# An LSTM with attention in its gaps on one core: scores spread over the steps, dummies taken out, a smaller first load, one product for the reciprocals

### What does this kernel compute?

```python
def step(carry, xp_t):                      # xp = x @ Wx + b
    h_bar = xp_t + prev_h @ Wh
    i, f, o = sigmoid(h_bar[:, 0:H]), sigmoid(h_bar[:, H:2*H]), sigmoid(h_bar[:, 2*H:3*H])
    g = tanh(h_bar[:, 3*H:])
    next_c = f * prev_c + i * g
    next_h = o * tanh(next_c)
...
x = x + lstm(x)
k, v = concat([k_img, k_word]), concat([v_img, v_word])
scores = where(causal, q @ k.T / sqrt(16), -10000.0) + mask
x = x + softmax(scores) @ v @ c_proj_w + c_proj_b
```

### Which lines change?

Rounded scores are issued one head to a step for B >= 4 (second half in steps 6 to 9, B = 4 in steps 3 to 6). Dummies go: for B > 4 those of step 9 and at L555, for B = 4 those of steps 3 and 5, and everywhere that of step 14 where the first output product of a batch entry is made (n = 1 and 5). ScalarE's queue loads 16 steps of x first instead of 64 third; the next load of x begins at step 16 and is issued ahead of the bias, and TensorE waits for it in step 0 instead of step 8. In the last part one product with the 128x128 selector gives every row its head's denominator, VectorE takes 128 columns of reciprocals, and the four spreading products go.

```diff
+            sp.dma_start(xT[:, :, STEPS:MORE_X, :], x_t[:, :, STEPS:MORE_X, :]).then_inc(loaded_x, 16)
             sp.dma_start(bx, b_x.partition_broadcast(P)).then_inc(loaded_bias, 16)
-            sp.dma_start(xT[:, :, XCH:MORE_X, :], x_t[:, :, XCH:MORE_X, :]).then_inc(loaded_x, 16)
...
+                first_product = n % TILES == 1
...
                     if B > CHUNK:
-                        return int(st in (9, 10, 11, 14))
-                    return int(st in (0, 3, 5, 8, 9, 12, 14))
+                        return int(st in (10, 11) or st == 14 and not first_product)
+                    if B == CHUNK:
+                        return int(st in (0, 8, 9, 12) or st == 14 and not first_product)
+                    return int(st in (0, 3, 5, 8, 9, 12) or st == 14 and not first_product)
...
-                            if n == 0 and i == PIECES:
+                            if n == 0 and i == 0:
                                 pe.wait_ge(loaded_x, 16 * 2)
...
                             scores_for_max(0, {3: (0, 1), 4: (2,), 5: (3,)}.get(st, ()))
-                            scores_for_max(1, {6: (0, 1), 7: (2,), 8: (3,)}.get(st, ()))
+                            scores_for_max(1, {6: (0,), 7: (1,), 8: (2,), 9: (3,)}.get(st, ()))
                         elif B == CHUNK:
-                            scores_for_max(0, {4: (0,), 5: (1,), 6: (2, 3)}.get(st, ()))
+                            scores_for_max(0, {3: (0,), 4: (1,), 5: (2,), 6: (3,)}.get(st, ()))
...
                         open_misc("pv")
-                        if B > CHUNK:
-                            mm(misc[:, P:2 * P], ident[:, :], tri[:, :], start=True, stop=True, skip_group_check=True)
...
-                def spread_reciprocals_of(count):
-                    pe.wait_ge(rec_made, count)
-                    for j in range(QUADS):
-                        last = mm(gp_o[quad(j), 0:BLOCK], rec_q[:, j:j + 1].to_broadcast([P, LANES]), ident[:, :],
-                                  start=True, stop=True, tile_position=(0, LANES * j))
-                    last.then_inc(spread, 1)
...
                     pe.wait_ge(pv_taken, count)
-                    mm(gp_o[:, 0:QUADS], oT[:, :], sel[:, ::LANES], start=True, stop=True).then_inc(den_cols, 1)
+                    mm(gp_o[:, 0:BLOCK], sel[:, :], oT[:, :], start=True, stop=True).then_inc(den_cols, 1)
...
+            act.dma_start(xT[:, :, 0:STEPS, :], x_t[:, :, 0:STEPS, :]).then_inc(loaded_first, 16)
             act.dma_start(bx_row, b_x.unsqueeze(0)).then_inc(loaded_row, 16)
             act.dma_start(condT[:], h0).then_inc(loaded_cond, 16)
-            act.dma_start(xT[:, :, 0:XCH, :], x_t[:, :, 0:XCH, :]).then_inc(loaded_first, 16)
...
-                    dve.wait_ge(spread, count)
-                    v.tensor_tensor(OT[:, :], oT[:, :], gp_o[:, 0:BLOCK], ALU.mult).then_inc(OT_made, 1)
+                    dve.wait_ge(rec_made, count)
+                    v.tensor_tensor(OT[:, :], oT[:, :], rec[:, :], ALU.mult).then_inc(OT_made, 1)
...
-                    v.reciprocal(rec_q[:, :], gp_o[:, 0:QUADS]).then_inc(rec_made, 1)
+                    v.reciprocal(rec[:, :], gp_o[:, 0:BLOCK]).then_inc(rec_made, 1)
```

More of the change, by code:

```diff
@@ L137, in lstm_attention @@
         rec_q = sb("rec_q", [P, QUADS])
+        rec = sb("rec", [P, BLOCK])
         OT = sb("OT", [P, BLOCK])
@@ L163, in lstm_attention @@
             "max0_done max_done mt_done max_ready q_ready")
-        q_proj, k_proj, v_proj, img_proj, img_scores, rows_proj, max_rows, pv_sums, den_cols, spread, out_proj = sems(
-            "q_proj k_proj v_proj img_proj img_scores rows_proj max_rows pv_sums den_cols spread out_proj")
+        q_proj, k_proj, v_proj, img_proj, img_scores, rows_proj, max_rows, pv_sums, den_cols, out_proj = sems(
+            "q_proj k_proj v_proj img_proj img_scores rows_proj max_rows pv_sums den_cols out_proj")
         qk_taken, v_taken, img_exp, pv_taken = sems("qk_taken v_taken img_exp pv_taken")
@@ L724, in last_body @@
                 scores_t(tile, range(CHUNK), total)
-                spread_reciprocals_of(i + 1)
                 if front:
@@ L750, in last_body @@
                     denominators_of(i + 2)
-                    spread_reciprocals_of(i + 2)
                     output_product(i, i + 2)
```

### What did one profiled run look like?

How to read it: one execution, slowest core, us unless ns; L and a number is a source line. 1 busy time by engine, 2 the same in 40 slices (tenths; PEclk the granted TensorE clock), 3 DMA queues, 4 the chain that set the end, 5 groups by cost and what they waited for, 6 DMA issues and landing times.

```text
span 2257.9 us, 139350 instructions
## 1 busy us (share of the span) xinstructions
PE 2038.3 (90%) x59756; PEld 1599.3 (71%) x59756; DVE 1648.2 (73%) x14473; ACT 1020.4 (45%) x4956; POOL 2.0 (0%) x5
## 2 busy tenths in 40 slices
PE   7888888888888889988999999999999999999998
PEld 5556666666776777777777777777777777777776
DVE  6777767767777777777777777777777777877854
ACT  2333344444444444444444444454455445455544
POOL 0000000000000000000000000000000000000000
PEclk9999999999999999999999999999999999999999
DMA  4010000000000000000000000000000000000000
GB/s 150 32 50 32 32 23 13 4 4 13 8 13 4 13 9 4 13 4 13 9 13 4 4 13 9 13 4 14 4 9 13 4 13 9 4 4 4 4 6 7
DMA packets 10520, 34.01 MB, mean 15 GB/s; under 512 B 1573, under 2 KB 4773, under 8 KB 9769
## 3 DMA queue, kind: packets, MB, share of 16 engines
q1 hardware_dynamic: 9480, 24.95, 3.1%
q10 hardware_dynamic: 418, 0.14, 0.0%
HBM read 15.64 MB, written 9.44 MB: 11 GB/s over the span
## 4 chain that ended last, share of the span: by engine, by line
PE 64%; DVE 27%; ACT 6%; issue 3%; DMA 0%; ACTq 0%
PE gates_ps L316 34%; DVE gates_t L956 12%; ACT tanh_oc L792 6%; DVE state L958 5%; DVE h_ring L964 5%; PE gates_o_ps L325 4%; DVE products L946 4%; PE scores_ps L372 4%; PE misc_ps L533 3%; PE scores_ps L386 3%; PE misc_ps L414 2%; PE misc_ps L534 2%; PE misc_ps L592 2%; PE scores_ps L375 1%; PE misc_ps L593 1%
## 5 line engine op out<-in xcount | busy, mean ns | idle before, releaser
L316 PE MATMUL gates_ps<-Wh,h_ring 128*2 128x96 f32 (+1 forms) x32768 | 876.0, 247 | 204.9 <-DVE h_ring L964 194.8
L316 PEld LDWEIGHTS gates_ps<-Wh,h_ring 128*2 128x2 f32 (+1 forms) x32768 | 644.6, 97 | 399.7 <-DVE h_ring L964 365.3
L784 ACT ACTIVATE state<-gates_t 128x6 f32<-128x6 f32 x2048 | 386.9, 213 | 971.7 <-DVE gates_t L956 971.6
L956 DVE STREAM_TRANSPOSE gates_t<-gates_ps 128x96 f32<-128x96 f32 x2048 | 459.1, 262 | 420.1 <-PE gates_ps L316 414.1
L792 ACT ACTIVATE tanh_oc<-state 128x4 f32<-128x4 f32 x2048 | 381.7, 206 | 162.0 <-DVE state L946 162.0
L946 DVE CUSTOM_DVE_ANT_1 products<-state 128x4 f32<-128x4 f32 x4096 | 423.4, 159 | 0.0
L325 PE MATMUL gates_o_ps<-Wh,h_ring 128*2 128x64 f32 (+3 forms) x16384 | 417.0, 219 | 1.2 <-issue 1.2
L964 DVE SCALAR_TENSOR_TENSOR h_ring<-tanh_oc 128x2 f32<-128x2 f32 x2048 | 329.0, 161 | 113.9
L946 DVE DVE_READ_ACCUMULATOR2_ANT state<- 128x1 f32 x4096 | 337.6, 82 | 0.0
L325 PEld LDWEIGHTS gates_o_ps<-Wh,h_ring 128*2 128x2 f32 (+3 forms) x16384 | 319.7, 98 | 1.4 <-issue 1.4
L958 DVE STREAM_TRANSPOSE state<-gates_o_ps 128x64 f32<-128x64 f32 x1024 | 255.5, 250 | 1.5 <-PE gates_o_ps L325 1.4
(11 more groups left out here) (149 smaller groups left out, 1417.0 us busy)
## 6 DMA issues: line engine op xcount, KB each, us to landing
gate_inputs<-PT SPq DMA_DIRECT2D x14, 512.0 KB, 2.8
xp_st<-gate_inputs SPq DMA_DIRECT2D x14, 512.0 KB, 3.9
out<-out_rows SPq DMA_DIRECT2D x16, 128.0 KB, 2.0
xT<-x_t SPq DMA_DIRECT2D x1, 1664.0 KB
kv_all<-wx SPq DMA_DIRECT2D x2, 512.0 KB, 5.3
Wh<-wh SPq DMA_DIRECT2D x2, 512.0 KB, 8.5
Wqk<-w_qk SPq DMA_DIRECT2D x1, 1024.0 KB
kv_all<-b_x SPq DMA_DIRECT2D x1, 512.0 KB, 10.3
```

What stands on the lines that cost most here:

```text
L316: last = mm(gp[b][LANES * j:LANES * j + BATCH * (st + 1), 0:IFG], lhsT, rhs[:, at:at + IFG], start=start, stop=stop, skip_group_check=True ...
L784: nc.scalar.activation(gates[:, b, :, 0:O_AT].rearrange("p r g -> p g r"), Tsb[b][:, :].rearrange("p (g r) -> p g r", g=O_AT)[:, :, BATCH ...
L956: v.transpose(Tsb[b][:, :], gp[b][:, 0:IFG]).then_inc(ifg_done[b], 1)
```

### How long did it take before?

| | |
|---|---|
| time, median of 3 runs | 2258.95 us (2257.46 to 2260.73) |
| time of the profiled execution | 2259.72 us |
| its span | 2257.9 us |
| busy PE, DVE, ACT | 2038.3, 1648.2, 1020.4 us |
| share of the chain that ended last: PE, DVE, ACT | 64%, 27%, 6% |
| granted TensorE clock, mean | 0.998 |
| dummies at L473 | 143.3 us busy in 640 matmuls (two records for each dummy) |

### Did it help?

The kernel needs nearly the same time, 0.43% less.

| | before | after |
|---|---|---|
| time, median of 6 runs | 2258.78 us | 2249.52 us |
| lowest to highest | 2257.46 to 2260.73 | 2244.64 to 2252.01 |
| ratio, 95% interval | | 0.9957 [0.9946, 0.9969] |
| time and span of the profiled execution | 2259.72, 2257.9 us | 2246.67, 2244.9 us |
| its mean granted clock | 0.998 | 0.997 |

What follows compares the result with a forecast made beforehand. TensorE was taken to bound the kernel in three places, chiefly the recurrence. Terms of 5, 2, 1.5 and 2.5 us summed to 11 us, of which 9.5 was taken off the time: 2249.5 us, range 2245.5 to 2253.5.

Steps and rivals of the forecast that it cites:

- Full steps: Recurrence, TensorE's chain: dropping a 0.42 us dummy and moving a second head (0.37 plus mask product) saves 5 us.
- 2 us for step 14: Dummy behind the first output product (0.22 us), on TensorE's chain: 14 tiles at 0.15 give 2 us.
- 0.3, 0.2 and 0.15 us per tile: Recurrence: gain counted for each of 8 tiles in the last part and the two before; some excess stays.
- The 1.5 us taken off for steps that are shorter behind a full one: Recurrence: steps shorter behind a full one take some gain back, so 9.5 us is taken off instead of 11.
- the forecast's excess of 0.5 us: Tile shown: ten steps between starts at 2043.26 and 2064.43 take 21.17 us, 0.5 above ten free ones.
- The start: First loads: with x early the first step begins near 12.5 instead of 14, saving 1.5 us.
- the new wait for the row picker: Step 0: the wait for more x and the row picker should fit in that step's slack.
- The last part: Four spreading products (0.35 us per tile) go, one product grows at most 0.1; eight tiles and shorter tail: 2.5 us.
- The granted clock: Without dummies it halves in some stretches; ten steps of 4 us instead of 2, about 2270 us; slower: 0.05.

### Why the forecast of 2249.5 us met the measured 2249.52

The main cause of the gain is the full steps of the recurrence, as forecast. Steps in which TensorE's attention work ran over now last as long as free ones: step 4 went from 2.26 to 2.06 us, step 6 from up to 2.30 to 2.06, step 14 from 2.14 to 2.08. The 896 steps behind the first 128 became 11.6 us shorter in the profiled execution, and with the changed steps alone the kernel took 2248.9 us instead of 2258.7. But that the number was met to a tenth is luck: the forecast's steps were 4.6 us too small, its terms for the start and the last part, 4 us together, did not come, and the clock took back about 3, where 1.5 had been taken off for another reason.

- **Full steps, forecast 5 us for the dummy and the spread scores and 2 us for step 14, less 1.5 us.** Mis-sized: 4.9 us came from the dropped dummy in step 4, 3.8 from one head of scores to a step, 3.1 from step 14, together 11.6 to 11.8. For the first two the forecast let part of the excess stay, 0.3, 0.2 and 0.15 us per tile in parts 7, 6 and 5. Measured were 0.44, 0.31 and 0.21, and 0.9 us in part 4, which it had left out. The 1.5 us taken off for steps that are shorter behind a full one was wrong: at TensorE a step of 2.33 us had one of 2.01 behind it, but the forecast's excess of 0.5 us was read over ten steps and so had that in it. At VectorE's transpositions every step behind a full one lasts 2.05 to 2.07 us before and after.
- **The start, forecast 1.5 us.** This failed. The profiled execution before started late: in it step 0 began at 13.93 us, in three other profiled kernels with the loads as before at 12.16 to 12.77. Over these four the first transposition came at 14.84 us on the mean, over four kernels with the new loads at 11.85, so 3.0 us earlier. But the first transposition of part 1 came at 282.01 and 281.89 us: the lead is 0.1 us by then. The forecast expected the new wait for the row picker to fit in step 0. In fact TensorE, done with step 0 early, waited 1.98 us for the picker, and the products behind that wait ran at half clock. Those products (L526) read x and its weights and not the picker, but the kernel counts picker and x on one semaphore: x had landed near 11.3 us (issued at 2.7, 8.6 to its landing), the picker at 13.66. A semaphore of its own for the picker was not tried. Nor did the smaller load of x clearly bring Wh earlier: the last piece of it was scaled from 11.84 us in the profiled execution before, but from 10.15 to 10.28 in the other three, and from 9.80 to 10.20 with the new loads.
- **The last part, forecast 2.5 us.** This failed: with the new last part alone the kernel took 2258.70 us beside 2258.66. The four spreading products, 0.35 us together, did go, but a tile became only 0.14 us shorter (12.31 to 12.17), because ScalarE's four exps (2.06 us) already ran beside TensorE's products there and now end last. The stretch between the two halves of the scores fell from 2.66 to 2.2 us, and the larger product of the denominators (0.42 us, before 0.32) and the slower restart behind the wait took most of that back. The reciprocals, 0.97 us for 128 columns in place of 0.19 for four, are hidden behind the exps: with a copy of 0.29 us in their place a tile took 12.16. Behind the last tile they show: the end of the kernel took 15.47 us where it had taken 14.48, about half of that difference from products at half clock, and so the gain of the tiles was gone. The Trainium skill, "VectorE: DVE Perf Modes", section "First, the fixed hardware budget", says that a reciprocal is an iterated divide on the engine's slices; that a reciprocal took over three times the copy of the same 128 columns agrees with it.
- **The granted clock, named as the way to slower and given almost no weight.** It did fall, by stretches and not for good. For more than four blocks of keys the change drops the dummy of step 9, and in some executions the next step runs at 1.2 instead of 2.4 GHz: 3.06 us instead of 2.06, and 1.15 us in all for one stretch. In the traces of five kernels without that dummy six such stretches lie in parts 5 and 6, each begun within 0.3 us of the start of step 10 (the trace of the changed kernel itself has none); in those of three kernels with it there is none in the recurrence behind the first 20 us. One more stretch, in part 1, had no dropped dummy ahead of it. Dropping that single dummy from the kernel before made it 2.6 us slower (2260.94 beside 2258.38) although nothing was added; putting it back into the changed kernel gave 2246.34 us, with runs 2.1 us apart instead of 7.4. So about 3 us of the gain were given back here (9.3 us gained, 12.0 with the dummy back, each beside its own runs of the kernel before). The intervals of the changed kernel (0.9946 to 0.9969) and of the one with the dummy back (0.9935 to 0.9962) overlap; the reverse experiment and the spread of the runs carry the point. The long executions of the changed kernel itself were not profiled.

The Trainium skill, "TensorE: Matmul & The Clock Gate", section "HAM oscillation — how this bites in real kernels", puts the cost of throttled time at half of it. The last part of the changed kernel agrees, where a stretch of 3.4 us at half clock fell on products that kept TensorE busy: that tile took 13.81 us instead of 12.17, 1.64 more. In the recurrence, where part of a step is other engines' time, a stretch cost 1.15.

The sum as it should have been: 11.6 us for the steps, 0.1 for the start, nothing for the last part, about 3 given back by the clock: some 9 us, where 9.3 was measured.

### What carries over to other kernels?

In a serial recurrence measure the excess of each step at the engine that every step passes once, here at VectorE's transposition: TensorE's starts gave 2.33 and 2.01 us where the transpositions gave 2.26 and 2.06. Over whole tiles both agree, and then nothing more has to be taken off. A product that does nothing costs nothing in a step with room and about 0.2 us in a full one, so take dummies out of the full steps; the one dropped from a light step cost 2.6 us over the whole kernel. Before pricing products on TensorE's chain, look at what runs beside them: here four products of 0.35 us together went, and a tile gained 0.14. Read a start from more than one execution: here the first transposition lay anywhere from 14.1 to 15.9 us in four kernels with the same loads.

### What did the runs show of the hardware?

The clock fell although TensorE had not stood still for long: it was busy 2.74 of the 3.70 us ahead of one such fall and 3.36 of 4.60 ahead of another, with the recurrence's regular pauses between the products. How the clock runs differs from one execution of the same program to the next (mean clocks 0.994 to 0.998 in the changed kernel), and the times with it: they lay 7.4 us apart, and 2.1 with the dummy of step 9 back. Such a spread is a first sign to look for.
